# Reordering the first group's up product, logits and weight remainders in an attention and mixture-of-experts block

**Profiler page.** The page is one execution under the profiler, slowest core; times in us unless marked ns, Lnnn a source line. Parts: engine busy times, 40 slices in busy tenths (PEclk is TensorE's granted clock), DMA queues, the critical chain, the costliest instruction groups (busy, mean ns, idle before and its releaser), DMA issues.

```text
span 213.5 us, 3689 instructions
## 1 busy us (share of the span) xinstructions
PE 195.6 (92%) x1116; PEld 162.2 (76%) x1116; DVE 172.0 (81%) x468; ACT 96.0 (45%) x199; POOL 114.3 (54%) x147
## 2 busy tenths in 40 slices
PE   7878798788999799999998999999997898999995
PEld 7855466567877479898886688898885898988894
DVE  6799999899969999986789999958799863834721
ACT  2572555260645393803542774505534344447600
POOL 6886887786099797461155885560346520009000
PEclk9999999997899999999999999999999699999999
DMA  6999320020023000000420000001000000010011
GB/s 171 370 371 317 103 69 7 2 75 3 0 74 100 0 3 0 0 7 22 147 74 0 0 0 0 0 25 49 25 0 3 0 2 26 27 49 0 0 51 50
DMA packets 10014, 11.86 MB, mean 56 GB/s; under 512 B 1168, under 2 KB 8464, under 8 KB 10000
## 3 DMA queue, kind: packets, MB, share of 16 engines
q1 hardware_dynamic: 9728, 11.43, 16.9%
q10 hardware_dynamic: 272, 0.26, 0.4%
HBM read 9.59 MB, written 2.10 MB: 55 GB/s over the span
## 4 chain that ended last, share of the span: by engine, by line
PE 44%; DVE 35%; issue 10%; ACT 4%; POOL 3%; DMA 2%; DVEq 1%; ACTq 0%
DVE z L769 8%; PE m_ps L291 6%; DVE z L752 6%; PE m_ps L293 6%; PE m_ps L292 6%; PE y_ps L317 6%; DVE z L759 5%; DVE st L722 5%; ACT xn L563 4%; DVE hw L874 3%; PE y_ps L318 3%; PE ob_ps L348 2%; DVE x_sb L789 2%; DMA x_sb<-x 2%; PE tr_ps L412 2%
## 5 line engine op out<-in xcount | busy, mean ns | idle before, releaser
L317 PE MATMUL y_ps<-kv,toep 128*128 128x320 f32 x128 | 46.8, 447 | 5.1 <-DVE z L759 4.6
L769 DVE TENSOR_TENSOR z<-z 128x512 f32<-128x512 f32 x64 | 44.2, 696 | 0.1
L1033 POOL TENSOR_TENSOR z<-z 128x128 f32<-128x128 f32 x32 | 17.1, 533 | 47.5 <-DVE z L769 47.5
L1026 POOL TENSOR_TENSOR kv<-kx 128x512 f32<-128x512 f32 x32 | 34.5, 1082 | 0.0
L1044 POOL TENSOR_TENSOR hl<-hw,hh 128x512 fp32r<-128x512 f32 x16 | 21.9, 1386 | 19.7 <-ACT hh L590 19.7
L590 ACT CAST hh<-hw 128x512 fp32r<-128x512 f32 x32 | 19.5, 625 | 28.3 <-DVE hw L874 28.3
L752 DVE TENSOR_TENSOR z<-y_ps,qx 128x320 f32<-128x320 f32 x64 | 30.7, 480 | 1.7 <-PE y_ps L318 1.6
L318 PEld LDWEIGHTS y_ps<-kv,toep 128*128 128x128 f32 x128 | 24.3, 190 | 10.2
L874 DVE TENSOR_TENSOR hw<-hg,ob_ps 128x512 f32<-128x512 f32 x32 | 21.3, 681 | 11.5 <-PE ob_ps L348 9.4
L317 PEld LDWEIGHTS y_ps<-kv,toep 128*128 128x128 f32 x128 | 20.9, 189 | 10.5 <-issue 6.1
L318 PE MATMUL y_ps<-kv,toep 128*128 128x160 f32 x128 | 27.8, 299 | 0.0
(11 more groups left out here) (133 smaller groups left out, 422.3 us busy)
## 6 DMA issues: line engine op xcount, KB each, us to landing
kx<-k SPq DMA_DIRECT2D x8, 384.0 KB, 3.2
toep<-ssm SPq DMA_DIRECT2D x4, 512.0 KB, 8.4
out<-x_sb SPq DMA_DIRECT2D x16, 128.0 KB, 1.7
x_sb<-x SPq DMA_DIRECT2D x3, 512.0 KB, 7.1
hw<-w SPq DMA_DIRECT2D x2, 512.0 KB, 12.3
pick<-w SPq DMA_DIRECT2D x1, 512.0 KB, 8.5
x_sb<-w SPq DMA_DIRECT2D x1, 512.0 KB, 5.6
x_sb<-x ACTq DMA_DIRECT2D x1, 256.0 KB, 3.2
```

The lines of the kernel that those rows point to most:

```text
L317: nc.tensor.matmul(yp[:, 0:2 * n], toep[:, h, 0:P], k, start=True, stop=False)
L769: nc.vector.tensor_tensor(zz[:, :, 0:n], zz[:, :, 0:n], zz[:, :, n:2 * n], ALU.add).then_inc((fold1, fold2)[k], 1)
L1026: nc.gpsimd.tensor_tensor(dst, near, far, ALU.mult).then_inc(kv_ok, 1)
```

**Timings so far.**

| | us |
|---|---|
| median of 3 runs | 215.36 (215.35 to 216.15) |
| the profiled execution | 215.18 |
| span of its trace | 213.5 |
| TensorE matmuls busy | 195.6 (92%) |
| VectorE busy | 172.0 (81%) |
| GpSimd busy | 114.3 (54%) |
| ScalarE busy | 96.0 (45%) |
| router step L834 (128x32), shortest / median / longest of 4 | 0.191 / 0.192 / 0.911 |

**Reference program.**

```python
def xattn(k, v, q, ssm_kernel, D):          # k = v = ctx, q = layernorm(x)
    kv = einsum('bhil,bhjl->bijhl', k_, v_)
    y = irfft(rfft(kv, 2L) * rfft(ssm_kernel, 2L))[..., :L]
    return einsum('bijhl,bhil->bjhl', y + kv * D, q_)

def ffn(x, w_gate, W1, b1, W2, b2):
    raw = softmax(x @ w_gate)
    top_w, idx = top_k(raw, 2)
    combine = sum(one_hot(idx, E) * softmax(top_w)[..., None], axis=1)
    for e in range(8):
        out += combine[:, e:e+1] * (gelu(x @ W1[e] + b1[e]) @ W2[e] + b2[e])

x = x + xattn(ctx, ctx, layernorm(x), ssm_kernel, D)
x = x + ffn(layernorm(x), w_gate, W1, b1, W2, b2)
```

**Change tried.** On TensorE, the pieces 2 and 3 of w1's low part are made later, after `attention_T(0)` and after `convolve(1, 1)`; ScalarE copies them correspondingly later. The wait for all low parts is ahead of the logits now. Of up(0, 0)'s six matmuls, the four that need only `xh` come before the first logits, and the two that need `xl` after them. On GpSimd the pieces 1 to 3 of w2's low part stand ahead of the fold of step 3 instead of behind the last product of pairs.

```diff
--- before.py
+++ after.py
@@ -329,6 +329,20 @@
                                 c == 0, c == NC - 1)
                 t.then_inc(m1_ok, 1)
 
+            def up_high():
+
+                pe.wait_ge(wl_ok, CHUNKS)
+                pe.wait_ge(xh_ok, NC)
+                for c in range(NC):
+                    nc.tensor.matmul(m1_ps[0][:], w1h[:, c, 0, :], xh[:, c, :], start=c == 0, stop=False)
+                    nc.tensor.matmul(m1_ps[0][:], w1l[:, c, 0, :], xh[:, c, :], start=False, stop=False)
+
+            def up_low():
+
+                for c in range(NC):
+                    t = nc.tensor.matmul(m1_ps[0][:], w1h[:, c, 0, :], xl[:, c, :], start=False, stop=c == NC - 1)
+                t.then_inc(m1_ok, 1)
+
             def combine_T(n):
 
                 pe.wait_ge(route, (n + 1) * ROUTE)
@@ -438,20 +452,20 @@
                 convolve(0, 6, True)
                 weight_low(1)
                 convolve(0, 7, True)
-                weight_low(2)
                 inputs_T(1)
                 convolve(1, 0)
                 attention_T(0, True)
+                weight_low(2)
+                convolve(1, 1)
                 weight_low(3)
-                convolve(1, 1)
                 convolve(1, 2)
                 normed_T(0)
                 convolve(1, 3)
                 pe.wait_ge(high_ok, PARTS)
                 pe.wait_ge(low_ok, 1)
+                up_high()
                 logits(0, range(GB))
-                pe.wait_ge(wl_ok, CHUNKS)
-                up(0, 0)
+                up_low()
                 up(0, 1)
                 convolve(1, 4)
                 up(0, 2)
@@ -627,14 +641,16 @@
                                  (b2r[:], b2_sb[:])):
                     nc.scalar.copy(dst, src).then_inc(high_ok, 1)
                 square(0, 7)
-                for j in range(3):
+                for j in range(2):
                     weight_low(j)
                     square(1, j)
+                square(1, 2)
                 inputs(1, 0)
                 inputs(1, 1)
                 square(1, 3)
+                weight_low(2)
+                square(1, 4)
                 weight_low(3)
-                square(1, 4)
                 square(1, 5)
                 normed(0)
                 square(1, 6)
@@ -1102,10 +1118,11 @@
                 rstd_2(0)
                 pairs(1, 3)
                 for s in range(4):
+                    if s == 3:
+                        for j in range(1, CHUNKS):
+                            weight_low(j)
                     folds(1, s)
                     pairs(1, s + 4)
-                for j in range(1, CHUNKS):
-                    weight_low(j)
                 folds(1, 4)
 
             def iteration(t, nxt):
```

**Outcome.** The kernel now needs 0.92% more time.

| | before | changed |
|---|---|---|
| median, us | 216.13 (18 runs) | 218.54 (18 runs, 216.25 to 219.88) |
| the profiled execution, us | 215.18 | 219.36 |
| its span, us | 213.5 | 217.6 |
| ratio to before | | 1.0092, 95% interval 1.0061 to 1.0124 |

The change made the kernel slower: by 2.0 us by the ratio, by 2.4 us by the medians. The ratio leaves out the executions that took over 1.5 per cent more than the fastest of the same kernel. The 18 executions of the kernel before in this table were measured beside the changed kernel; the 215.36 us above came from its first three.

The account below looks back on a forecast made before the run. The prediction took the chain of waits through VectorE until about 66 us, and through TensorE from 50.7 to 61.2 us, as the bound. It summed 215.36 + 1.6 - 0.75 = 216.2 us, range 214.2 to 218.0.

Parts of the forecast that it names:

- The router held up by GpSimd: Router on VectorE: three low parts of about 1.2 us hold tdif by 1.9 us and the router's end by 2.8.
- The first weighing 1.6 us later: Behind the router: GELU, third up, combine transpose and spread follow its late end, so the first weighing comes some 1.6 us later.
- VectorE's 1.48 us to spare: VectorE before the first weighing: 1.48 us of slack, set against the router's delay of 2.8 us.
- The fall of TensorE's clock: TensorE idle up to 3 us before the third up; a clock fall on the combine path costs another 1.5 us, 217.8.
- 0.75 us given back where the low parts had been: VectorE, at GpSimd's 60.8 to 65.3 us: moving w2's low parts away relieves the b2r difference and a fold, credited 0.75 us.
- The fold of 0.85 us: VectorE fold beside w2's low parts in their old place: took 0.85 us instead of 0.60, part of the 0.75 us credit.
- At most 0.2 us from four up matmuls ahead of the logits: TensorE, first up projection: four products fill the wait for xl, freeing 0.9 to 1.7 us, at most 0.2 at the end.

**Why the prediction was wrong: the direction of the sum held, two of its terms did not.**

The main cause of the outcome is that GpSimd's three low parts of the second weight ran at the same time as the router on VectorE. Moving only them made the kernel take 1.0100 (1.0076 to 1.0124) of the time before, the full change 1.0092 (1.0061 to 1.0124); the full change with these three instructions held until the router's last step took 1.0007 (0.9984 to 1.0029), and everything but their move 0.9987 (0.9964 to 1.001). In the changed kernel this cost comes in two parts, the router's own delay and a half clock on TensorE behind it; the prediction's sum had the first and not the second.

Part of the distance from the forecast 216.2 us to the measured 218.54 us is not the change at all: the forecast was added to 215.36 us, and the kernel before took 216.13 us when the two were measured side by side, 0.77 us more. The change itself was forecast at 0.85 us (1.6 - 0.75) and cost 2.0 us by the ratio, 2.4 by the medians.

**The router held up by GpSimd: right in kind, and near in size.** The prediction read from one router step of 0.91 us beside a GpSimd product that each further product would hold one step. It forecast 1.9 us on the value that feeds the router's second exp and 2.8 us on the router's end. Measured from the subtraction that makes xl in the same trace, the exp came 1.65 us later (8.36 against 6.71) and the router's last step 2.58 us later (11.57 against 8.99). Steps of 128x4 and 128x32 elements took 0.76, 1.19 and 1.14 us, each until GpSimd's product ended. By the page "SBUF — State Buffer" of the Trainium skill, section "Who interferes with whom", a VectorE instruction with two SBUF inputs contends with a GpSimd instruction that reads SBUF, and the one that comes second is blocked until the other ends. The traces agree: these two-input steps waited to the end of the product, one more (0.18 us) got through at the change from one product to the next, and a reduction took 0.19 us and a reciprocal 0.17 beside one. With the three low parts moved alone, the exp came 2.82 us late in the profiled execution (9.53 against 6.71) and the weighing 2.65 us, with the clock at 1.00 from 58 to 66 us: the router's delay is 1.65 or 2.82 us by which steps the products meet.

**The first weighing 1.6 us later: right for this cause alone, by another path than the one given.** With the second stretch of half clock taken away by filling TensorE's gap with eight matmuls, the weighing, VectorE's first product of a GELU with its combine weights, came 1.48 us later than before (14.43 against 12.95). The prediction named VectorE's 1.48 us to spare, but 2.8 less 1.48 gives 1.3 and not 1.6. The delay came through the exp, the GELU and the third up product (1.65 us late, then 1.49, then 1.48 at the weighing), and VectorE still had 0.35 us to spare.

**The fall of TensorE's clock: seen, but left out of the sum. This is the step that failed.** The prediction named the idle stretch ahead of the third up product, and a half clock behind it worth 1.5 us, but only as a side case, and built its figure of 216.2 us without it. In the profiled execution TensorE stood idle for 2.13 us, was granted half clock from 60 to about 63 us, and the path from the third up product over the transpose and the spread of the combine weights took 1.59 us more than with the gap filled (weighing at 16.02 against 14.43). Over all executions filling the gap moved the ratio from 1.0092 (1.0061 to 1.0124) to 1.0052 (1.0028 to 1.0075); the intervals overlap, so the size over all executions is not settled. The mean granted clock of each execution fits a fall that strikes most of them: the changed kernel took a median of 216.7 us in the five executions with 0.99, 218.5 in seven with 0.984 and 219.1 in four with 0.976 (two of 219.8 and 219.9 us at 0.98 left out). A mean does not tell where a stretch lay, and a low one need not cost: the kernel before took 215.8 to 216.2 us in its executions with 0.99 and, but for two, 215.8 to 216.8 in those with 0.976, and with GpSimd's part put back three with 0.976 took 215.8 to 215.9.

**0.75 us given back where the low parts had been: too large, about 0.2 us.** In the profiled execution the lag was 3.07 us at the weighing and 2.85 us at the next group. The fold of 0.85 us took 0.41 us, 0.44 us saved where the prediction had counted 0.25. The subtraction for b2's low part, 0.78 us before, still took 0.71 us; it now ran beside GpSimd's fold of step 4, which had moved up into the same place. The next two folds took 0.75 and 0.83 us instead of 0.70 and 0.59, beside other products of GpSimd, and so took 0.29 us back. Here GpSimd's next products filled most of the place that the low parts had left.

**At most 0.2 us from four up matmuls ahead of the logits: right.** The third up product needs the first GELU, and that waits for the router's exp. With the TensorE and ScalarE part alone the third up started 0.13 us earlier (9.00 against 9.13 us), and TensorE stood idle for 2.15 us ahead of it: the matmuls saved, and the half clock that this execution was spared ahead of the gap, turned into a wait.

In the profiled execution the lag of 2.85 us splits into 1.48 us through the router, 1.59 us through the clock and 0.22 us given back; the split between the first two is where the kernel with the gap filled puts it. The ratio over all executions, about 2.0 us, is smaller, which would follow if some executions are spared the second term.

**What stays open.** The gap ahead of the third up was 2.15 us long with the TensorE and ScalarE part alone and 2.13 us in the changed kernel. The first took 217.4 us in two executions of twelve, one of them the profiled one with the half clock on the combine path, and 215.1 to 216.1 in the others; the second loses more than the router explains. Why the fall would strike more often in the changed kernel was not tested; only these two traces show it. One more trace hints at an answer: with the low parts held until after the router, a first stretch of half clock slowed the convolution ahead of the gap, which was then 0.51 us long, and no second stretch came. In the changed kernel that first stretch was there too, and the late exp left 2.13 us in spite of it. Why moving the low parts alone costs as much as the full change, by one term instead of two, is known only from one trace of each. Nor was it tried to put the low parts into a stretch in which VectorE reads PSUM alone.

**What to carry to other kernels.**

An engine that looks free is no free place for work if it shares SBUF with a chain of tiny dependent VectorE steps: here each long GpSimd product held one two-input step of the chain to its end, so price it so, and start such work behind the chain. When work is taken off TensorE ahead of a wait that another engine sets, the time saved becomes idle time; look where the granted clock goes after it, and put its price into the sum if the next thing on TensorE is on the critical path. Count from an event ahead of the change, as two executions can differ by a microsecond before it.

**What the runs showed of the hardware.**

- Eight matmuls whose results nobody reads, of 512 columns each and in the gap, removed the half clock behind it and made the combine path 1.59 us shorter.
- How many router steps are caught depends on the phase. With GpSimd's part alone five steps (0.37, 0.74, 1.20, 0.78 and 1.20 us) were held ahead of the exp, in the changed kernel three (0.92, 0.76 and 1.19, the first of them as before the change) ahead of it and one (1.14) behind it.
- Either side can be the one that waits. GpSimd's product took 1.26 us beside the router's small steps, and 1.6 us beside VectorE's folds in the kernel before (3.20 us for two). With the TensorE and ScalarE part alone the same two products took 2.53 us beside the folds, and a fold of 128x512 took 1.71 us instead of 0.68.
